# The last 256 rows of a Mamba block with FFN taken as two blocks of 128, two banks for the FFN before them, and pairwise copies of scan states

## The chip, the cores and the metric

The kernel runs on one core of one Trainium2 chip. Its time is device microseconds from launch to end, as the median of several runs. The core has TensorE (PE, with its weight loads as PEld), VectorE (DVE), ScalarE (ACT), GpSimd (POOL) and SyncE (SP, which here only starts DMAs). Each engine works through its own list of instructions in order, and engines wait for each other through semaphores.

## The reference

Input x is 4 sequences of 1024 rows with 256 columns, all float32. The reference computes a state-space layer, a LayerNorm, an FFN and a second LayerNorm:

```
xz = x @ in_proj_w.T ; x_, z = split(xz)              # 512 channels each
u  = silu(depthwise_conv4(x_) + conv_b)
dt, B, C = split(u @ x_proj_w.T, [16, 16, 16])
delta = softplus(dt @ dt_proj_w.T + 2 * dt_proj_b)
state[l] = exp(delta[l] * A) * state[l-1] + delta[l] * B[l] * u[l]      # 512 channels x 16 states
y = sum_n state[l, :, n] * C[l, n] + u * D
x1  = layernorm(x + (y * silu(z)) @ out_proj_w.T)
out = layernorm(x1 + relu(x1 @ w1 + b1) @ w2 + b2)    # width 1024
```

## The kernel before

**Units and slots.** The 4096 rows are cut into 8 units of 512 rows; two units make one sequence. A unit has 64 slots. Channels lie on partitions, in four blocks of 128. In slots 0 to 31 of a unit channel blocks 0 and 1 go through the 16 states, in slots 32 to 63 blocks 2 and 3; one slot is one channel block of one state (128 x 512), one *step* is two slots. In the last unit it is otherwise: slots 0 to 31 take all four channel blocks of its first 256 rows, slots 32 to 63 those of its last 256 rows, in instructions of 256 columns. So the first 256 rows are scanned to the end at slot 32.

**A step.** POOL multiplies du by a row of B (L452, in the last unit L446: dbu). ACT makes exp(delta*A) (L555, last unit L548) in one of three PSUM banks of the ring dA. DVE scans (L752, last unit L745). Of the 16 states of a half, seven are multiplied by C on POOL (L465: gg; their scan writes h), nine on DVE (L780, last unit L774: gd; their scan writes back into dA). PE adds the products transposed into y (L855). dbu has three buffers, h and gg two, gd four. The end of a scan is kept for the next unit: for a DVE state by two one-column copies (L768), of one slot each.

**The rest of a unit.** Around the steps lie, at slots that tables at the head of the file give, the projection, convolution and silu of the next unit, its softplus (DT_ACT, DT_DVE, LN_ACT, DELTA_DVE), du (DU_GP), silu(z) (Z_ACT), and the row work of units already scanned, in pairs of row blocks (w, p) of 256 rows. The row work of a pair is: gate on DVE (L823), O projection (O_PE), copy (E1_ACT), statistics (R1_DVE, L705 and L710), eps and sign (M1_ACT), power -1/2 on POOL (POW1_GP), normalization on ACT (N1_ACT, L499 to L504), transposes (T_PE), copies x1T and x1b (T_ACT, L679 and L683), first FFN layer in four groups (F1_PE, F1_ACT), second layer (F2_PE), then the same LayerNorm again (E2, R2, M2, POW2, N2) and the store (OUT_SP, L412). The last two units take their slots from tables END_*, whose slots count from the start of the last unit; slots from 64 on lie behind its last scan. There every engine simply works through what is left, in the order of the slots, and within a slot in the order of the code.

A transpose through PE is one record of 128 columns; every other float32 matmul stands in the trace as two records, each with a weight load.

**Waits in code that the steps speak of.** ACT may write dA for slot i when slot i-3 has been used up; POOL's gg of step t waits for the second scan of t; the second FFN layer waits for all eight blocks of hid; in the last pair the transposes wait behind the second layer of the pair before it:

```
                        elif p:
                            pe.wait_ge(s_hid, WT * (2 * w + 1))
```

Of the kernel before, what the change touches and what calls it, by code (L numbers as in the profile page):

```python
# [9 lines left out]
P = 128  # L10
# [27 lines left out]
X_PE, X_ACT = (0, 0, 4, 10), (3, 4, 15, 16)  # L38
CONV_PE, U_ACT = (0, 0, 1, 1, 12, 12, 14, 15), (8, 12, 20, 24)
XD_PE, XD_ACT = (16, 23), 28  # L40
DT_PE, DT_ACT = (29, 33, 37, 41), (35, 36, 36, 38, 39, 39, 44, 44, 47, 48, 49, 49)
DT_DVE, LN_ACT, DELTA_DVE = (35, 36, 39, 41, 47, 48, 48, 49), (51, 51), (49, 49, 50, 51)
DU_GP = (52, 52, 63, 63)
FIRST_X_PE, FIRST_X_ACT = (5, 5, 7, 8), (2, 2, 3, 5)
FIRST_TAP_DVE = (0, 1, 2)
FIRST_CONV_PE, FIRST_U_ACT = (13, 14), (4, 8, 19, 24)
FIRST_DT_PE, FIRST_DT_ACT = (29, 52, 54, 59), (28, 29, 33, 28, 36, 37, 45, 45, 48, 45, 50, 53)
FIRST_DT_DVE, FIRST_LN_ACT, FIRST_DELTA_DVE = (10, 19, 23, 34, 45, 45, 59, 65), (37, 66), (36, 43, 65, 65)
FIRST_DU_GP = (22, 48, 71, 94)

XT_SP, ROWS_SP, XZ_SP = 20, 36, 40
Z_PE, Z_ACT = (25, 26, 51, 51), (30, 30, 63, 63)
LAST_Z_PE, LAST_Z_ACT = (9, 13, 24, 29), (27, 27, 35, 35)

UD_ACT, OPEN_PE, EV_ACT = (-21, 8), 3, (38, 39)
YT_PE, GATE_DVE = (35, 36), (41, 42)
ACC_VE, ACC_POOL = 1, 4

O_PE, R1_DVE, POW1_GP, N1_ACT = ((8, 9), (15, 15)), ((14, 14), (24, 29)), (16, 42), ((16, 17, 18), (42, 42, 43))
T_PE, T_ACT = (19, 38), ((27, 27, 27), (46, 46, 46))  # L60
F1_PE, F1_ACT = ((26, 28, 29, 32), (43, 43, 50, 52)), ((31, 33, 35, 36), (48, 51, 55, 57))
# [12 lines left out]
END_T_ACT = ((21, 22, 22), (43, 44, 46), (61, 76, 79), (98, 101, 104))
END_F1_PE = ((21, 21, 26, 28), (41, 43, 45, 49), (60, 64, 76, 76), (96, 97, 99, 104))
END_F1_ACT = ((24, 29, 31, 34), (48, 49, 52, 54), (69, 78, 80, 83), (99, 101, 109, 114))
END_F2_PE = ((29, 30, 31, 33), (50, 53, 58, 58), (86, 89, 92, 93), (109, 111, 117, 123))
END_E2_ACT = (41, 67, 99, 121)
END_R2_DVE = ((50, 71), (71, 75), (103, 108), (112, 116))
END_M2_ACT = (77, 79, 107, 122)  # L80
END_POW2_GP = (68, 105, 117, 119)
END_N2_ACT = ((77, 80, 83), (99, 100, 113), (109, 114, 115), (125, 125, 125))
END_OUT_SP = (63, 69, 90, 119)
# [23 lines left out]
def due_rows(s, q, tasks, end):  # L107

    found = []
    for w in (s - 2, s - 1, s):  # L110
        for p in range(2) if 0 <= w < UNITS else ():
# [45 lines left out]

def kept(t):
# [913 lines left out]
```

## Time and profile before

| | |
|---|---|
| median of 3 runs | 1000.89 us (1000.86 to 1002.07) |
| profiled execution, its own time | 1000.79 us |
| its span, first to last instruction | 998.6 us |
| POOL, DVE, PE, ACT busy | 92%, 90%, 88%, 82% |
| mean granted TensorE clock | 0.954 of 2.4 GHz |

The profiled execution is 2.19 us longer than its span, for what lies around the first and last instruction. A busy share is an average over stretches with different limits; the rows below are by stretch. In a timeline row the two numbers ahead are start and length in us. Lengths overlap a little from one instruction to the next on the same engine, so that costs are best read from start to start.

### The profile page before, as it was taken

Reading aid. Unit: us, or ns where it says so; the run is one execution under the profiler, and the core shown is the slowest. Engines: PE = TensorE matmul, PEld = TensorE weight load, DVE = VectorE, ACT = ScalarE, POOL = GpSimd, SP = SyncE. Lnnn points to the kernel's source line nnn. Section 1 sums busy time; section 2 is a strip of 40 time slices with the busy share of each in tenths; the row PEclk is TensorE's granted clock in tenths of the full one; section 3 lists DMA queues with packets and bytes.
Section 4 is the critical chain, followed back from the end, with each engine's and each line's share of the span. In section 5 each row is a group of like instructions: output and inputs, shape, how many; then the busy total and the mean of one; then the engine's idle time right before and its main releaser. Section 6 shows DMA issues by size and latency. Waiting matters only on the chain. (4 is left out here: it accounts for less than half of the span.)

```text
span 998.6 us, 14509 instructions
## 1 busy us (share of the span) xinstructions
PE 873.8 (88%) x4410; PEld 638.8 (64%) x4410; DVE 901.4 (90%) x1298; ACT 816.5 (82%) x1488; POOL 919.9 (92%) x447
## 2 busy tenths in 40 slices
PE   7398558997999989998999979999899977779896
PEld 3155445676766766676765867677766766657785
DVE  3589999999999999999999999999999999999940
ACT  3887768889689987899698997899798996689744
POOL 2599999999999999999999999999999999999910
PEclk9598779999999999999999999999999999799999
DMA  7345545455445544545444535455445553333200
GB/s 229 118 141 181 175 127 167 153 169 168 147 136 183 176 148 148 184 162 170 148 157 154 199 127 178 150 171 176 156 135 166 161 165 91 82 75 80 72 11 32
DMA packets 87580, 143.96 MB, mean 144 GB/s; under 512 B 11088, under 2 KB 24912, under 8 KB 87504
## 3 DMA queue, kind: packets, MB, share of 16 engines
q1 hardware_dynamic: 87232, 142.53, 44.6%
q8 instruction: 35, 0.57, 0.2%
q10 hardware_dynamic: 272, 0.52, 0.1%
q14 instruction: 41, 0.34, 0.1%
HBM read 138.30 MB, written 4.72 MB: 143 GB/s over the span
## 5 line engine op out<-in xcount | busy, mean ns | idle before, releaser
L452 POOL TENSOR_TENSOR dbu<-du,bbc 128x1024 f32<-128x1024 f32 x224 | 531.1, 2424 | 0.3
L555 ACT ACTIVATE dA<-delta,A 128x512 f32<-128x512 f32 x448 | 299.0, 684 | 73.6 <-DVE gd L780 62.7
L465 POOL TENSOR_TENSOR gg<-h,cbc 128x1024 f32<-128x1024 f32 x112 | 270.5, 2415 | 6.1 <-DVE h L752 3.5
L855 PE MATMUL y<-ident,gd 128*128 128x128 f32 x1152 | 172.2, 280 | 20.2 <-DVE gd L780 19.6
L752 DVE TENSOR_TENSOR_SCAN dA<-dA,dbu 128x512 f32<-128x512 f32 x144 | 170.1, 1214 | 6.2 <-POOL dbu L452 3.0
L855 PEld LDWEIGHTS y<-ident,gd 128*128 128x128 f32 x1152 | 138.9, 145 | 50.3 <-DVE gd L780 28.1
L780 DVE TENSOR_TENSOR gd<-dA,cbc 128x512 f32<-128x512 f32 x252 | 165.0, 677 | 0.0
L844 PE MATMUL pb<-x1T,w 128*128 128x256 f32 x416 | 109.1, 408 | 37.2 <-ACT hid L689 31.6
L752 DVE TENSOR_TENSOR_SCAN h<-dA,dbu 128x512 f32<-128x512 f32 x112 | 133.0, 1209 | 9.5 <-ACT dA L555 9.3
L752 DVE TENSOR_TENSOR_SCAN dA<-dA,state,dbu 128x512 f32<-128x512 f32 x108 | 134.0, 1273 | 4.4 <-ACT dA L555 2.5
L855 PE MATMUL y<-ident,gg 128*128 128x128 f32 x896 | 119.9, 278 | 1.1 <-POOL gg L465 1.1
L844 PEld LDWEIGHTS pb<-x1T,w 128*128 128x128 f32 x416 | 80.5, 202 | 60.9 <-ACT hid L689 40.9
L855 PEld LDWEIGHTS y<-ident,gg 128*128 128x128 f32 x896 | 104.5, 144 | 13.1 <-issue 10.8
L844 PE MATMUL pb<-w,hid 128*128 128x256 f32 x480 | 110.6, 381 | 1.4 <-issue 1.0
L752 DVE TENSOR_TENSOR_SCAN h<-dA,state,dbu 128x512 f32<-128x512 f32 x84 | 104.6, 1269 | 5.3 <-ACT dA L555 5.3
L844 PEld LDWEIGHTS pb<-w,hid 128*128 128x128 f32 x480 | 88.3, 190 | 17.7 <-ACT hid L689 5.6
L446 POOL TENSOR_TENSOR dbu<-du,bbc 128x1024 f32<-128x1024 f32 x32 | 75.1, 2368 | 0.1
L548 ACT ACTIVATE dA<-delta,A 128x256 f32<-128x256 f32 x128 | 54.4, 465 | 19.1 <-DVE gd L774 18.2
L555 ACT ACT_TABLE_LOAD x49 | 62.9, 1283 | 0.9
L479 POOL TENSOR_TENSOR du<-delta,u 128x512 f32<-128x512 f32 x32 | 40.9, 1327 | 21.4 <-DVE delta L811 21.4
L844 PE MATMUL pb<-woT,zg 128*128 128x256 f32 x240 | 56.9, 380 | 0.8 <-DVE zg L823 0.8
L844 PE MATMUL pc<-xs,diagW 128*128 128x512 f32 x112 | 51.5, 592 | 0.0
(151 smaller groups left out, 1357.2 us busy)
## 6 DMA issues: line engine op xcount, KB each, us to landing
bbc<-bc_rows SPq DMA_DIRECT2D x224, 256.0 KB, 3.7
cbc<-bc_rows SPq DMA_DIRECT2D x224, 256.0 KB, 3.5
xT<-in_xT SPq DMA_DIRECT2D x8, 512.0 KB, 5.3
xz<-in_xT SPq DMA_DIRECT2D x8, 512.0 KB, 5.1
out<-y SPq DMA_DIRECT2D x16, 256.0 KB, 2.5
bbc<-bc_rows SPq DMA_DIRECT2D x32, 128.0 KB, 3.2
cbc<-bc_rows SPq DMA_DIRECT2D x32, 128.0 KB, 3.2
w<-in_w SPq DMA_DIRECT2D x2, 1024.0 KB, 8.5
```

Of the source, the lines that this page charges most:

```text
L446: nc.gpsimd.tensor_tensor(dbu[:, t % DB_RING, :].rearrange("p (a l) -> p a l", a=KT), du[:, at:at + 2, :, half * HL:(half + 1) * HL].rearr ...
L452: nc.gpsimd.tensor_tensor(dbu[:, t % DB_RING, :].rearrange("p (a l) -> p a l", a=2), du[:, slot_of(s, 2 * half)], bbc[:, t % B_RING, :].un ...
L465: nc.gpsimd.tensor_tensor(gg[:, j % GG_RING, :].rearrange("p (a l) -> p a l", a=parts), h[:, j % H_RING, :].rearrange("p (a l) -> p a l", ...
L479: nc.gpsimd.tensor_tensor(du[:, at, c % 2, :], delta[:, at, c % 2, :], u[:, at, c % 2, :], ALU.mult).then_inc(s_du, 1)
L548: step = nc.scalar.activation(dA[:, i % DA_RING, a * HL:(a + 1) * HL], delta[:, slot_of(s, k), a, half * HL:(half + 1) * HL], ACT.Exp, sca ...
L555: nc.scalar.activation(dA[:, i % DA_RING, :], delta[:, slot_of(s, k), b, :], ACT.Exp, scale=A[:, k, n:n + 1]).then_inc(s_da, 1)
L752: nc.vector.tensor_tensor_scan(out, a0, d0, 0.0 if first else state[:, KT * n + k:KT * n + k + 1], ALU.mult, ALU.add).then_inc(s_scan, 1)
L780: nc.vector.tensor_tensor(gd[:, j % GD_RING, :], dA[:, i % DA_RING, :], cbc[:, t % C_RING, :], ALU.mult).then_inc(s_cd, 1)
L844: return nc.tensor.matmul(out, lhsT, rhs, start=start, stop=stop)
L855: step = nc.tensor.matmul(y[:, at[0], at[1]:at[1] + P], src[:, a * width + tb * P:a * width + (tb + 1) * P], ident[:], start=fresh, stop=T ...
```

## The change

Six things change.

1. The pair (7, 1), the last 256 rows, no longer goes through the pair code. Its two row blocks t = 0 and 1 have lists of their own (FIN_*), with instructions of half the columns: projection of block t into a bank of its own, copy of 256 columns, one bn_stats and one bn_aggr, powers of one column, normalization, two transposes, x1T and x1b of 128 columns, first FFN layer in two groups of four blocks with 128 moving columns, second layer, second LayerNorm, and a store of 128 KB each.
2. The first FFN layer of both pairs of unit 6 and of pair (7, 0) alternates between two banks; for unit 6 the second bank is pa.
3. Ends of states of DVE steps in units 0, 2, 4 and 6 are copied by one instruction of two columns where the two dA banks of the step lie side by side, which is two steps of three. The copy then stands behind the product of the first slot, and ACT waits for it before it writes that bank anew.
4. The tables of all other work are new too: most entries move by 0 to 4 slots. Of those that move further, silu(z) of the last unit goes from slots 27, 27, 35, 35 to 20, 20, 29, 40; R2 of pair (6, 0) from 50 and 71 to 76 and 79; the first LayerNorm of pair (7, 0) from slots 52 to 58 to slots 62 to 70; its first FFN group from 60 to 66; softplus work on DVE from 35, 36, 39, 41, 47, 48, 48, 49 to 38, 40, 40, 41, 46, 48, 49, 49.
5. PE adds DVE products one slot later and POOL products one slot earlier (ACC_VE, ACC_POOL).
6. The wait quoted above is gone: the transposes of the last rows stand in the list behind the second layer of pair (7, 0), and have banks of their own.

```diff
-DT_PE, DT_ACT = (29, 33, 37, 41), (35, 36, 36, 38, 39, 39, 44, 44, 47, 48, 49, 49)
-DT_DVE, LN_ACT, DELTA_DVE = (35, 36, 39, 41, 47, 48, 48, 49), (51, 51), (49, 49, 50, 51)
-FIRST_DT_PE, FIRST_DT_ACT = (29, 52, 54, 59), (28, 29, 33, 28, 36, 37, 45, 45, 48, 45, 50, 53)
+DT_PE, DT_ACT = (29, 33, 37, 42), (33, 35, 38, 39, 39, 40, 44, 44, 44, 47, 48, 48)
+DT_DVE, LN_ACT, DELTA_DVE = (38, 40, 40, 41, 46, 48, 49, 49), (51, 51), (49, 49, 50, 51)
+FIRST_DT_PE, FIRST_DT_ACT = (23, 32, 33, 55), (33, 33, 41, 44, 49, 53, 58, 60, 61, 61, 62, 63)
...
-LAST_Z_PE, LAST_Z_ACT = (9, 13, 24, 29), (27, 27, 35, 35)
-UD_ACT, OPEN_PE, EV_ACT = (-21, 8), 3, (38, 39)
-ACC_VE, ACC_POOL = 1, 4
+LAST_Z_PE, LAST_Z_ACT = (0, 16, 21, 21), (20, 20, 29, 40)
+UD_ACT, OPEN_PE, EV_ACT = (-8, 4), 3, (39, 40)
+ACC_VE, ACC_POOL = 2, 3
...
-END_R1_DVE = ((13, 14), (18, 20), (48, 48), (91, 98))
-END_POW1_GP = (19, 32, 55, 102)
-END_T_PE = (17, 37, 57, 94)
-END_F1_PE = ((21, 21, 26, 28), (41, 43, 45, 49), (60, 64, 76, 76), (96, 97, 99, 104))
-END_F2_PE = ((29, 30, 31, 33), (50, 53, 58, 58), (86, 89, 92, 93), (109, 111, 117, 123))
-END_R2_DVE = ((50, 71), (71, 75), (103, 108), (112, 116))
+END_R1_DVE = ((16, 17), (18, 21), (52, 54))
+END_POW1_GP = (22, 30, 65)
+END_T_PE = (22, 37, 63)
+END_F1_PE = ((25, 29, 30, 32), (44, 47, 47, 47), (66, 71, 77, 77))
+END_F2_PE = ((33, 33, 33, 33), (51, 53, 58, 62), (80, 80, 84, 87))
+END_R2_DVE = ((76, 79), (81, 83), (106, 117))
...
+FIN_O_PE = (75, 77)
+FIN_T_PE = (88, 95)
+FIN_T_ACT = (101, 101)
+FIN_F1_PE = (105, 107, 107, 110)
+FIN_F1_ACT = (104, 105, 109, 111)
+FIN_F2_PE = (121, 124)
...
+            elif neighbours(t):
+                if b:
+                    k, low = KT * n + 2 * half, (i - 1) % DA_RING
+                    nc.vector.tensor_copy(state[:, k:k + 2].unsqueeze(2),
+                                          dA[:, low:low + 2, L - 1:L]).then_inc(s_save, 1)
...
+    for t in due_final(s, q, FIN_R1_DVE):
+        dve.wait_ge(s_fe1, t + 1)
+        nc.vector.bn_stats(fstats[:, t, :], x1[:, 1, t, :]).then_inc(s_fst1, 1)
+        dve.wait_ge(s_fst1, t + 1)
+        nc.vector.bn_aggr(fmv[:, t, :], fstats[:, t, :]).then_inc(s_fvar1, 1)
...
+    for part in due_final(s, q, FIN_F1_PE):
+        t, g = divmod(part, 2)
+        pe.wait_ge(s_fx1T, t + 1)
+        pe.wait_ge(s_hid, WT * (2 * LAST + 1))
+        for a in range(4):
+            for c in range(MT):
+                at = (4 * g + a) * P
+                last = mm(final_bank("f1", part)[:, a * P:(a + 1) * P], w1[:, c, at:at + P],
+                          x1T[:, c, t * P:(t + 1) * P], c == 0, c == MT - 1)
+        last.then_inc(s_ff1, 1)
```

## Rows read from the trace of the kernel before

**Rows 1.** Windows: busy us of each engine by stretch, then clock and DMA.
```profile
60.00:836.00 776.00, 706.92 (x3600) 511.65 (x3598) 748.64 (x1018) 666.91 (x1156) 775.18 (x364) 0.97 0.50 160
836.00:957.00 121.00, 96.49 (x563) 81.76 (x561) 118.01 (x223) 90.98 (x219) 112.58 (x53) 0.92 0.27 71
```
**Rows 2.** Waits, us, times, longest: DVE, from 836 to 957.
```profile
DVE h L745 <- ACT dA L548: 1.8, 2, 1.4
DVE dA L745 <- ACT dA L548: 1.0, 2, 0.5
```
**Rows 3.** Timeline of POOL: first gg, then two in unit 3.
```profile
44.97 2.36 POOL L465 TENSOR_TENSOR gg<-h,cbc 128x1024 f32<-128x1024 f32 x1 [1.51 <-DVE h L752]
...
450.09 2.41 POOL L465 TENSOR_TENSOR gg<-h,cbc 128x1024 f32<-128x1024 f32 x1
...
481.68 2.46 POOL L465 TENSOR_TENSOR gg<-h,cbc 128x1024 f32<-128x1024 f32 x1
```
**Rows 4.** Timeline of DVE in unit 3, around slots 37 and 53.
```profile
448.70 1.27 DVE L752 TENSOR_TENSOR_SCAN h<-dA,state,dbu 128x512 f32<-128x512 f32 x1
...
478.84 2.44 DVE L752 TENSOR_TENSOR_SCAN h<-dA,state,dbu 128x512 f32<-128x512 f32 x2
```
**Rows 5.** Timeline of ACT during the first softplus.
```profile
38.41 0.63 ACT L630 ACTIVATE sp_t<-sp_t 128x512 f32<-128x512 f32 x1
38.94 0.58 ACT L626 ACTIVATE sp_t<-pc 128x512 f32<-128x512 f32 x1
...
40.51 0.62 ACT L630 ACTIVATE sp_t<-sp_t 128x512 f32<-128x512 f32 x1
41.17 0.69 ACT L633 ACTIVATE pc<-sp_t,one 128x512 f32<-128x512 f32 x1
```
**Rows 6.** Timeline of ACT: silu(z) of the last unit, second half.
```profile
902.92 1.28 ACT L616 ACT_TABLE_LOAD   x1
...
906.62 1.67 ACT L548 ACTIVATE dA<-delta,A 128x256 f32<-128x256 f32 x4
```
**Rows 7.** Timeline of DVE at the end of the last unit.
```profile
932.53 0.73 DVE L705 BATCH_NORM_STATS2 stats<-y 128x6 f32<-128x256 f32 x2
933.17 1.38 DVE L745 TENSOR_TENSOR_SCAN dA<-dA,state,dbu 128x256 f32<-128x256 f32 x2
...
952.69 2.68 DVE L745 TENSOR_TENSOR_SCAN dA<-dA,state,dbu 128x256 f32<-128x256 f32 x4 [0.53 <-ACT dA L548]
955.28 1.27 DVE L774 TENSOR_TENSOR gd<-dA,cbc 128x512 f32<-128x512 f32 x2
```
**Rows 8.** Timeline of PE behind the last scan.
```profile
957.10 1.25 PE L844 MATMUL pc<-x1T,w 128*128 128x256 f32 x5
...
958.83 1.04 PE L965 MATMUL dA<-ident,yT 128*128 128x128 f32 x8
959.70 1.89 PE L844 MATMUL pa<-x1T,w 128*128 128x256 f32 x8
961.43 1.89 PE L844 MATMUL pc<-x1T,w 128*128 128x256 f32 x8
...
975.68 1.99 PE L844 MATMUL pc<-x1T,w 128*128 128x256 f32 x8 [0.69 <-ACT x1T L679]
...
983.88 3.69 PE L844 MATMUL pb<-w,hid 128*128 128x256 f32 x16 [1.02 <-issue]
```
**Rows 9.** Timeline of PEld: loads of 128 and of 48 columns.
```profile
17.80 0.19 PEld L844 LDWEIGHTS y<-xs,diagW 128*128 128x128 f32 x1 [0.24 <-issue]
...
19.74 0.12 PEld L844 LDWEIGHTS pa<-u,xpT 128*48 128x48 f32 x1 [0.31 <-issue]
```
**Rows 10.** Timeline of ACT, DVE and POOL: the last LayerNorm.
```profile
991.50 0.60 ACT L656 ACTIVATE y<-pb 128x512 f32<-128x512 f32 x1 [6.74 <-PE pb L1030]
992.13 0.75 DVE L705 BATCH_NORM_STATS2 stats<-y 128x6 f32<-128x256 f32 x2 [14.94 <-ACT y L656]
...
994.90 1.09 ACT L504 ACTIVATE y<-y,nm,rs 128x256 f32<-128x256 f32 x2
```

More of the change, by code:

```diff
@@ L110, in due_rows @@
     for w in (s - 2, s - 1, s):
[L111 removed]
+        for p in range(1 if w == LAST else 2) if 0 <= w < UNITS else ():
             if w < LAST - 1:
@@ L122, in convolved, with due_final @@
     return KT * v + c + 1 - TAP_TILES
+def due_final(s, q, tasks):
+    return [part for part, slot in enumerate(tasks) if QS * (s - LAST) + q == slot]
 def single(tasks):
@@ L155, in keeps_state, with neighbours @@
     return s % 2 == 0 or (s == LAST and half == 0)
+def neighbours(t):
+    return t // SPU < LAST and 2 * t % DA_RING < DA_RING - 1
 def kept(t):
@@ L165 @@
     of_pool, of_own = KEPT[-1] if KEPT else (0, 0)
-    KEPT.append((of_pool + (keeps_state(step) and on_pool(step)), of_own + 2 * (keeps_state(step) and not on_pool(step))))
+    copies = 1 if neighbours(step) else 2
+    KEPT.append((of_pool + (keeps_state(step) and on_pool(step)),
+                 of_own + copies * (keeps_state(step) and not on_pool(step))))
 def build(nc, x_d, xT_d, winT_d, convw_d, convb_d, xpT_d, dtT_d, alog_d, dskip_d, woT_d, w1_d, b1_d, w2_d,
@@ L313, in build @@
         s_y2 = sem("s_y2")
+        s_fo = sem("s_fo")
+        s_fe1 = sem("s_fe1")
+        s_fst1 = sem("s_fst1")
+        s_fvar1 = sem("s_fvar1")
+        s_feps1 = sem("s_feps1")
+        s_frs1 = sem("s_frs1")
+        s_fnm1 = sem("s_fnm1")
+        s_fx1 = sem("s_fx1")
+        s_ftp = sem("s_ftp")
+        s_fx1T = sem("s_fx1T")
+        s_fx1b = sem("s_fx1b")
+        s_ff1 = sem("s_ff1")
+        s_fhid = sem("s_fhid")
+        s_ff2 = sem("s_ff2")
+        s_fe2 = sem("s_fe2")
+        s_fst2 = sem("s_fst2")
+        s_fvar2 = sem("s_fvar2")
+        s_feps2 = sem("s_feps2")
+        s_frs2 = sem("s_frs2")
+        s_fnm2 = sem("s_fnm2")
+        s_fy2 = sem("s_fy2")
         s_out = [sem(f"s_out{i}") for i in range(2)]
@@ new lines, in _ @@
+                    for t in due_final(s, q, FIN_N1_ACT):
+                        act.wait_ge(s_frs1, t + 1)
+                        nc.scalar.activation(nm1[:, 1, t:t + 1], nm1[:, 1, t:t + 1], ACT.Copy,
+                                             scale=rs1[:, 1, t:t + 1]).then_inc(s_fnm1, 1)
+                        act.wait_ge(s_fnm1, t + 1)
+                        normalize(x1[:, 1], nm1[:, 1], rs1[:, 1], s_fx1, t)
+                    for t in due_final(s, q, FIN_T_ACT):
+                        act.wait_ge(s_ftp, t + 1)
+                        act.wait_ge(s_f2, 2 * LAST + 1)
+                        turned = final_bank("turn", t)
+                        nc.scalar.activation(x1T[:, :, t * P:(t + 1) * P],
+                                             turned[:, 0:DM].rearrange("p (c l) -> p c l", c=MT),
+                                             ACT.Copy).then_inc(s_fx1T, 1)
+                        for c in range(MT):
+                            nc.scalar.activation(x1b[:, c, t * P:(t + 1) * P], turned[:, c * P:(c + 1) * P],
+                                                 ACT.Identity, bias=b2[:, c:c + 1]).then_inc(s_fx1b, 1)
@@ new lines, in _ @@
+                    for part in due_final(s, q, FIN_F1_ACT):
+                        t, g = divmod(part, 2)
+                        act.wait_ge(s_ff1, part + 1)
+                        for a in range(4):
+                            f = 4 * g + a
+                            nc.scalar.activation(hid[:, f, t * P:(t + 1) * P],
+                                                 final_bank("f1", part)[:, a * P:(a + 1) * P],
+                                                 ACT.Relu, bias=b1[:, f:f + 1]).then_inc(s_fhid, 1)
@@ L700, in _ @@
+                    for t in due_final(s, q, FIN_N2_ACT):
+                        act.wait_ge(s_frs2, t + 1)
+                        nc.scalar.activation(nm2[:, 1, t:t + 1], nm2[:, 1, t:t + 1], ACT.Copy,
+                                             scale=rs2[:, 1, t:t + 1]).then_inc(s_fnm2, 1)
+                        act.wait_ge(s_fnm2, t + 1)
+                        normalize(y2[:, 1], nm2[:, 1], rs2[:, 1], s_fy2, t)
         @block.vector
@@ L858, in add_rows, with project, project_rest @@
                 return step
+            def project(out, w, at, groups=range(KT)):
+                for c in groups:
+                    mm(out, zg[:, c, at:at + P], woT[:, c, :], c == 0, False)
+            def project_rest(out, w, at):
+                for a in range(MT):
+                    last = nc.tensor.matmul(out[:, a * P:(a + 1) * P], xz[:, w % 2, a, at:at + P], ident[:],
+                                            start=False, stop=a == MT - 1, is_transpose=True)
+                return last
             pe.wait_ge(s_const, 4)
```

185 lines of the change are left out of this document (127 added, 58 removed).

## The prediction

> **What bounds the kernel now.** First the windows. From 60 to 836 us, the stretch of the whole units, POOL is busy 775.18 of 776.00 us and DVE 748.64 [rows 1]: POOL sets the pace, DVE has 3.5% of slack. From 836 to 957, the last unit, it is the other way round: DVE 118.01 of 121.00, POOL 112.58 [rows 1]. Then the waits of DVE in the last unit: 1.8 us in two and 1.0 us in two, all for exponentials from ACT [rows 2]. So the last unit ends when DVE is through with its list. Last the timelines behind the last scan. The last product of a scan ends at 956.55, PE's additions of it at 957.10, and from there PE's starts follow each other without a break except for 0.69 us before the first FFN layer of the last pair and 1.02 us before the second [rows 7, 8]. PE therefore bounds the time from 957.1 to 991.5. What then follows until 998.6 is one chain through ACT, DVE, POOL, ACT and a store [rows 10]. I read the change against these four stretches: POOL, DVE, PE, last chain.
>
> **The start: +0.3 us.** Up to the first du the lists keep their work; ACT only takes softplus block by block instead of two blocks interleaved. The first du waits on DVE in both cases. Behind it, blocks 2 and 3 now run one after the other as well. An ACT instruction that needs nothing from the one before starts 0.10 us before its end (38.94 against 38.41 + 0.63), a dependent one 0.04 us behind it (41.17 against 40.51 + 0.62) [rows 5]. Two more instructions become dependent: 2 x 0.14 = 0.28 us, by which the first exponential, the first scan and the first gg are later, and POOL already waits for that scan, 1.51 us [rows 3]. Bounds: 0 if the wait for PE ahead of it hides the loss; 0.8 if the second gg loses as much again.
>
> **The whole units: 0.** POOL's instructions are the same in number and size, so its 775 us stay unless it has to wait. Where is it near to that? A gg starts once DVE has done the second scan of its step. In unit 3 the gg at 450.09 starts 0.12 us behind its scan's end (448.70 + 1.27) and the one at 481.68 0.40 us behind (478.84 + 2.44) [rows 3, 4]; Units 2 to 6 repeat both within 0.2 us. The first place lies at slots 36 to 40. The two softplus instructions that DVE had ahead of it (slots 35 and 36) now lie behind it: some 1.2 us of relief. The second lies at slot 53, and by then DVE has done the same instructions in both versions, minus a few state copies. POW1 and POW2 come earlier on POOL, which delays gg more than the scans. So I see no new wait. The 48 copies that go (18 DVE steps in each of 4 units, two thirds of them) are worth nothing here: DVE is not the bound, and POOL hides them. Nor does ACT's added wait cost: the bank comes free one product and one copy later than one of its halves did, and two exponentials lie ahead of DVE. Bounds: nothing below, since POOL is full; above, 0.4 us of margin in six units, see the rivals.
>
> **The last unit, on DVE: -2.0 us.** The statistics of pair (6, 0), at slot 50, go behind the last scan: 933.17 - 932.53 = 0.64 us [rows 7]. One bn_aggr pair of unit 5 moves into the unit before, about 0.14. The last step's scans waited 0.53 us for an exponential [rows 7]: ACT stood in its list at the x1T copy of pair (7, 0), behind PE. That copy is now at slot 70, and ACT has nothing ahead of the exponential that waits for PE: -0.53. The switches to silu and back: ACT makes no exponential for 906.62 - 902.92 = 3.70 us in a pair of z blocks [rows 6]; with one block it is one instruction less, about 0.5. Against the break and one exponential of a slot (half of 1.67, 0.84 [rows 6]), DVE has three scans of 1.34 in hand and often a pair of products of 1.27: 4.0 to 5.3 us [rows 7]. Before, the two breaks let it wait 0.5 (half of the 1.0) and 1.4 us [rows 2]. By the same count I put the three new breaks at 0.6 (slot 20, a pair, other ACT work before it), 0.4 (slot 29) and 0.2 (slot 40): 1.2 against 1.9, so -0.7. Sum: 0.64 + 0.14 + 0.53 + 0.7 = 2.0. POW1 of (7, 0) leaves POOL ahead of its last dbu, so that POOL isn't in the way. Bounds: if each break costs as much as the worst of before, 3 x 1.4 = 4.2 against 1.9, it is -1.3 + 2.3 = +1.0; if none costs anything, -1.3 - 1.9 = -3.2.
>
> **PE behind the last scan: +0.2 us.** The list from the last additions on was: F1 of (7, 0) three groups, yT, two projections, F2, four transposes, F1, F2. A group of 8 records at 256 columns is 961.43 - 959.70 = 1.73 us, 0.216 a record; 8 transposes of 128 columns are 959.70 - 958.83 = 0.87, 0.109 each [rows 8]. Now all four groups of F1 (7, 0) stand behind the additions: +1.73. The first layer of the last rows is 64 records of 128 columns instead of 32 of 256. At 0.109 that is 6.97 against 6.92 us: no change. Of the idle times, the 0.69 before F1 shrinks by some 0.37: two transposes of the other block (2 x 0.109) and a copy of half the columns (0.15 less) cover it. The 1.02 before F2 goes, since block 0's hid is finished while PE works on block 1: an ACT instruction of 128 columns takes less than one of 256, 1.67 / 4 = 0.42 us [rows 6], so four take less than 1.7 against PE's 1.75 for the group: hidden even at the bound. The list before was 34.40 us long, 957.10 to 991.50 [rows 8, 10]; now 34.4 + 1.73 - 0.37 - 1.02 = 34.7, less some 0.1 of small gaps: 34.6.
>
> The Trainium skill ("TensorE: Matmul & The Clock Gate", Back-to-back issue gap) speaks against narrow matmuls: in a stream with weight loads the spacing is set by both, 81 ns at 128 columns where the columns alone would give 56. No run here shows that for these records, whereas the transposes, each with its own load, keep 0.109 us [rows 8]. As an estimate by that page's ratio, 64 records would cost 0.158 instead of 0.109 us each, 3.1 us more.
>
> **The last chain: -1.3 us.** It ran from 991.50 to 998.6 on a pair. For one block, by halves of [rows 10] as an estimate: the copy of 512 columns, 0.60, becomes one of 256, near 0.45 (four of 256 take 1.67 [rows 6]); of two bn_stats in 0.75 us one goes, 0.34; two normalizations in 1.09 become one, 0.5 less; one bn_aggr and one one-column shift less, 0.1 and 0.2. Together 0.15 + 0.34 + 0.5 + 0.3 = 1.3. Bounds: 0.8, if the small ones cost no start of their own, and 1.6 with a shorter store; the store of half the size I leave at its time.
>
> **Sum.** 0.3 + 0 - 2.0 + 0.2 - 1.3 = -2.8. From the profiled execution's span of 998.6 us that leads to 995.8, and from its own time, 1000.79, to 998.0. The median of the runs, 1000.89, is 0.1 above it: 998.1. I give 998.2, since ACT's list behind the scans is tight at two places (hid of (7, 0) is ready about 1 us before PE needs it).
>
> **The rivals.** (a) Only the tail is gained: the third silu break costs DVE as much as the worst of before. Against my -2.0 for that unit it could come to +1.0, 3.0 more; half of it is likely: 999.7 to 1001.2. For it speaks that other ACT work (state copies, hid, x1b) falls between; against it, that the first break of before cost only 0.5 [rows 2]. (b) Narrow records are bound by their weight load. The mean PEld of these matmuls looks long, but 128 columns take 0.19 and 48 take 0.12 us [rows 9]: 0.07 for 80 columns, 0.11 for 128, so that a load fits under 0.109. If nothing is saved by narrowness, 64 x (0.216 - 0.109) = +6.9, to 1005; half of that, 1001.6. (c) The other side, slower: POOL waits at slot 56. From the point at which DVE gets more than 0.40 us later there [rows 3, 4], every further us is lost in each of six units; 1.2 us late, as when ACT's logarithms or the new z slots leave DVE idle once between slots 35 and 53, gives 6 x 0.8 = 4.8: 1003. Against it: DVE's own work up to slot 53 is the same, and over the whole units it has 27 us idle [rows 1]. (d) More than forecast: the start's POOL waits shrink with the new order and DVE never waits: 996.5.
>
> **How the numbers follow.** Forecast 0.52, (a) 0.20, (b) 0.06, (c) 0.12, (d) 0.10. 0.2% is 2.0 us, about what a measurement of this kernel can tell from no change: 998.9 and 1002.9 are the limits. The forecast lies only 0.7 inside, so a quarter of its share and most of (a) count as the same. Faster 0.50, same 0.35, slower 0.15. Range: 996.4 (just below (d)) to 1002.0, which holds (a) and the mild form of (b) and leaves out the rest of (b) and (c).
>
> **What would show it.** Right: POOL busy over 775 us between 60 and 836 again, last scan product ending near 954.9, PE from its last addition to the last record 34.6 us, last copy to end of span near 5.8 us. An F1 group of the last rows longer than 1.8 us for 16 records shows (b); gg waits of POOL in every unit show (c); DVE waits for exponentials over 2 us in the last unit show (a).

## The result and the profile after

The changed kernel takes 1011.23 us (median of 4 runs, 1007.78 to 1011.95) against 1001.48 (4 runs, 1000.86 to 1002.27): ratio 1.0091, 95% interval 1.0077 to 1.0105. It is 9 to 10 us slower: the medians differ by 9.75 us, the ratio stands for 9.1. 998.2 was forecast and the range ended at 1002.0. The profiled execution took 1011.95 us, its span is 1010.0, 11.4 more than before.

Windows of the changed kernel: length, busy us of PE, PEld, DVE, ACT and POOL, clock, DMA share, GB/s.

```profile
60.00:836.00 776.00, 703.43 (x3547) 509.44 (x3547) 731.59 (x958) 660.86 (x1140) 764.20 (x359) 0.95 0.50 159
836.00:970.00 134.00, 107.36 (x616) 90.06 (x616) 130.69 (x232) 101.43 (x236) 125.95 (x59) 0.94 0.27 77
```

Against [rows 1] POOL is busy 11 us less in the stretch in which it was full, with five instructions fewer. It hasn't less to do, it waits. Its waits from 60 to 840 us in the changed kernel (us in total, times, longest), 11.8 us together:

```profile
POOL dbu L510 <- DMA bbc<-bc_rows: 4.9, 5, 1.3
POOL rs L530 <- ACT rs L561: 3.7, 6, 0.7
POOL du L545 <- DVE delta L934: 3.2, 5, 1.1
```

The same view of the kernel before has one row:

```profile
POOL gg L465 <- DVE h L752: 0.5, 1, 0.5
```

The timeline of POOL gives the length of a unit. The first dbu of unit 2 and of the last unit, before:

```profile
267.36 2.39 POOL L452 TENSOR_TENSOR dbu<-du,bbc 128x1024 f32<-128x1024 f32 x1
...
838.60 2.38 POOL L446 TENSOR_TENSOR dbu<-du,bbc 128x1024 f32<-128x1024 f32 x1
```

and after:

```profile
270.18 2.37 POOL L510 TENSOR_TENSOR dbu<-du,bbc 128x1024 f32<-128x1024 f32 x1
...
852.07 2.36 POOL L504 TENSOR_TENSOR dbu<-du,bbc 128x1024 f32<-128x1024 f32 x1
```

Five units took 571.2 us, 114.25 each, and now take 581.9, 116.38 each: 10.7 us more. This *mean unit* is the measure in all experiments below. The other stretches of the 11.4 us: the first dbu starts 2.0 us later (38.49 against 36.50), from it to unit 2 another 0.8 are lost, the last unit gains 0.5, and behind the last scans (968.34 in place of 955.37) 1.6 us are gained: the tail does what it was to do.

Where the waits come from can be read in unit 3. First SP, which issues the rows of B and C (L433) and the stores (L467) in one list:

```profile
438.92 0.32 SPq L433 DMA_DIRECT2D cbc<-bc_rows  x1
443.78 0.39 SPq L467 DMA_DIRECT2D out<-y  x1
444.21 0.47 SPq L433 DMA_DIRECT2D bbc<-bc_rows  x1
444.73 0.46 SPq L433 DMA_DIRECT2D cbc<-bc_rows  x1
```

Then POOL:

```profile
444.72 0.69 POOL L530 TENSOR_TENSOR rs<-rs,mhalf 128x2 f32<-128x2 f32 x1 [0.54 <-ACT rs L561]
445.38 2.37 POOL L510 TENSOR_TENSOR dbu<-du,bbc 128x1024 f32<-128x1024 f32 x1
448.70 2.36 POOL L510 TENSOR_TENSOR dbu<-du,bbc 128x1024 f32<-128x1024 f32 x1 [0.96 <-DMA bbc<-bc_rows]
...
481.90 2.50 POOL L545 TENSOR_TENSOR du<-delta,u 128x512 f32<-128x512 f32 x2 [0.66 <-DVE delta L934]
```

SP issues nothing between 439.2 and 443.8, because the store of a pair (slot 93, before 103) stands at the head of its list until ACT has normalized; the loads behind it leave in a bunch, and POOL gets a row of B 0.96 us late. The third row of the waits, du, leads back through ACT. Its timeline:

```profile
477.00 0.84 ACT L757 ACTIVATE hid<-pb,b 128x256 f32<-128x256 f32 x2 [1.44 <-PE pb L977]
477.73 1.30 ACT L623 ACTIVATE dA<-delta,A 128x512 f32<-128x512 f32 x2
479.05 1.28 ACT L711 ACT_TABLE_LOAD   x1
```

and that of DVE:

```profile
481.07 0.75 DVE L934 SCALAR_TENSOR_TENSOR delta<-pa,ln,delta 128x512 f32<-128x512 f32 x1 [1.37 <-ACT pa L711]
```

ACT stands 1.44 us for the first FFN group of the second pair (*turned*, that is transposed on PE, at slot 43, before 38), its logarithms are late, DVE's delta is late by 1.37 and POOL's du by 0.66.

PE's row for that group, and the windows around it, show a second part of this that the place of the turn alone does not tell:

```profile
473.21 3.75 PE L977 MATMUL pb<-x1T,w 128*128 128x256 f32 x8 [3.52 <-ACT x1b L751]
```

```profile
469.00:473.20 4.20, 0.66 (x4) 0.44 (x5) 4.20 (x5) 3.61 (x8) 4.20 (x3) 0.81 0.62 222
473.20:477.00 3.80, 3.79 (x10) 2.98 (x11) 3.80 (x5) 2.33 (x4) 3.80 (x3) 0.50 0.39 94
```

PE had stood 3.52 us for the late turn and its copies, the granted clock fell to 0.50 (1.2 GHz), and the eight records took 3.75 us where they take 1.89 at 1.00. At 1.89 the group would have ended at 475.1, ahead of the 475.56 from which ACT stood for it, so by this estimate all of the 1.44 us is the price of the slow clock behind the idle time. The same group takes 3.75 us in each of five units (240, 357, 473, 589 and 706 us), behind 3.4 to 3.5 us of idle time. The kernel before has its fall of the clock at the third group of the pair instead, at 475.58 in this unit (2.41 us behind 3.06 idle), and POOL does not wait there.

Behind the last scans, PE and then the last chain, after:

```profile
970.07 1.89 PE L977 MATMUL pa<-x1T,w 128*128 128x256 f32 x8
...
989.95 2.05 PE L977 MATMUL pa<-x1T,w 128*128 128x128 f32 x16 [0.25 <-ACT x1T L797]
991.84 1.95 PE L977 MATMUL pc<-x1T,w 128*128 128x128 f32 x16
993.62 3.74 PE L977 MATMUL dA<-x1T,w 128*128 128x128 f32 x32
997.20 3.62 PE L977 MATMUL pb<-w,hid 128*128 128x256 f32 x16
...
1004.75 0.38 ACT L774 ACTIVATE y<-y 128x256 f32<-128x256 f32 x1 [0.60 <-PE y L1201]
```

PE's list is 1004.71 - 970.07 = 34.6 us long (34.40 before), the last chain 1010.0 - 1004.75 = 5.25 (7.1 before).

### The profile page after: what moved, and what is told of

It reads as the page before. It is cut to its first block and busy times, and to the rows that moved or that the text cites. A ratio compares the mean times of both kernels' runs of the same rounds, so it can differ in the third digit from the quotient of the medians.

```text
span 1010.0 us, 14595 instructions
## 1 busy us (share of the span) xinstructions
PE 882.3 (87%) x4442; PEld 646.7 (64%) x4442; DVE 897.8 (89%) x1250; ACT 823.8 (82%) x1507; POOL 921.3 (91%) x449
## 5 line engine op out<-in xcount | busy, mean ns | idle before, releaser
L523 POOL TENSOR_TENSOR gg<-h,cbc 128x1024 f32<-128x1024 f32 x112 | 265.6, 2371 | 3.9 <-DVE h L870 2.9
L988 PE MATMUL y<-ident,gd 128*128 128x128 f32 x1152 | 164.0, 283 | 12.8 <-DVE gd L903 10.6
L988 PE MATMUL y<-ident,gg 128*128 128x128 f32 x896 | 123.4, 283 | 14.7 <-POOL gg L523 14.5
L988 PEld LDWEIGHTS y<-ident,gg 128*128 128x128 f32 x896 | 107.8, 147 | 35.7 <-POOL gg L523 22.0
L977 PE MATMUL pb<-w,hid 128*128 128x256 f32 x464 | 106.4, 380 | 0.6 <-ACT hid L757 0.6
L977 PEld LDWEIGHTS pb<-w,hid 128*128 128x128 f32 x464 | 85.9, 190 | 17.7 <-ACT hid L757 4.7
L977 PEld LDWEIGHTS pb<-woT,zg 128*128 128x128 f32 x240 | 43.6, 191 | 21.8 <-DVE zg L946 11.9
```

The lines of the kernel that those rows point to most:

```text
L523: nc.gpsimd.tensor_tensor(gg[:, j % GG_RING, :].rearrange("p (a l) -> p a l", a=parts), h[:, j % H_RING, :].rearrange("p (a l) -> p a l", ...
L977: return nc.tensor.matmul(out, lhsT, rhs, start=start, stop=stop)
L988: step = nc.tensor.matmul(y[:, at[0], at[1]:at[1] + P], src[:, a * width + tb * P:a * width + (tb + 1) * P], ident[:], start=fresh, stop=T ...
```

## The experiments

All ratios are to the kernel before, run beside it on the same chip (medians 1001.46 to 1002.27 there). "Mean unit" is worked out from POOL's first dbu of units 2 and 7 as above, in one trace of each kernel. The kernel before and eight kernels with its lists for whole units, or one number of them changed, read 114.18 to 114.42, so that 0.25 us is about what this measure can tell apart.

**Pairwise copies alone** (before_pairs), put into the kernel before:

```diff
+                            elif neighbours(t):
+                                if b:
+                                    nc.vector.tensor_copy(state[:, k:k + 2].unsqueeze(2), dA[:, low:low + 2, L - 1:L])
```

> The kernel before with one part of the change alone: ends of states copied in pairs, with ACT's wait for the copy. Theory A (POOL's three new waits per unit are the loss): no POOL wait comes of this, whole-unit period stays at 114.2 us, time within 0.2% of before. Theory B (the copy holds up ACT: in the changed kernel ACT waited 26.0 us in total for it, and DVE then for ACT): period 115 to 116 us, 4 to 8 us slower.

1001.52 us, ratio 0.9998 (0.9989 to 1.0008). The copies cost nothing and bring nothing there.

**Store put back** (out_later), in the changed kernel:

```diff
-POW2_GP, N2_ACT, OUT_SP = (79, 95), ((78, 92, 94), (106, 117, 124)), (93, 122)
+POW2_GP, N2_ACT, OUT_SP = (79, 95), ((78, 92, 94), (106, 117, 124)), (103, 123)
```

> The changed kernel with the two stores of a pair back at slots 103 and 123 (instead of 93 and 122), nothing else. Theory A: SP no longer stands at the store while rows of B are due, POOL's waits for bbc (4.9 us in units 2 to 6 and 1.7 in the last) go, the period of units 2 to 6 falls from 116.4 to 115.4, the time by 5 to 6.5 us, to 1005 to 1006. Theory C (the period is set by DVE or ACT, and POOL's waits only show it): the wait at du or at the power grows by as much, period 116.4, time 1010 to 1012.

1004.97 us, ratio 1.0028 (1.0016 to 1.0040): 6.3 us of the loss go with the two numbers of one table. POOL's waits from 60 to 840 us then are

```profile
POOL rs L530 <- ACT rs L561: 3.9, 6, 0.7
POOL du L545 <- DVE delta L934: 3.1, 5, 0.9
```

so the wait for the load is gone, the others are as they were; mean unit 115.38, which is 5.0 us in five units.

**All three moved back** (three_later): the store, the power at slot 39 in place of 33, the third du at 63 in place of 55.

```diff
-DU_GP = (52, 52, 55, 63)
+DU_GP = (52, 52, 63, 63)
-... POW1_GP ... = ... (21, 33) ...
+... POW1_GP ... = ... (21, 39) ...
```

> The changed kernel with three things back: stores at 103 and 123, the power -1/2 of the second pair at POOL's slot 39 instead of 33 (42 before), third du at slot 63 instead of 55. Theory A: POOL waits for nothing in units 2 to 6, period 114.2 us, time 1011.2 - 11.7 = 998 to 1001 us. Theory B or C: period stays above 115.5, time above 1005.

1008.83 us, ratio 1.0069 (1.0052 to 1.0085), mean unit 116.14, 4 us slower than the store alone. My theory that POOL's named waits add up, and can be taken off one by one, falls here. Its waits:

```profile
POOL gg L523 <- DVE h L870: 6.9, 12, 0.9
POOL du L545 <- DVE delta L934: 4.4, 6, 1.0
```

No wait for the power is left, and 6.9 us at gg are new.

**Store and power** (out_pow), du as changed:

> The changed kernel with the store back at slot 103 and the power of the second pair's first LayerNorm at slot 39 in place of 33; du stays where the change put it (52, 52, 55, 63). It is the run with all three moved without its move of du. If that run's loss came from du (third at 63 in place of 55), this takes 1005.0 - 3.9 = about 1001 us with periods near 114.9; if the power is what only trades one wait for another, POOL stands at gg for what it no longer stands at the power, and it takes 1005 to 1009 us.

1005.53 us, ratio 1.0046 (1.0031 to 1.0061), mean unit 115.29. That is the second case expected. The power only trades one wait for another (3.1 us in six at gg), and the further loss of the run before, 0.85 us a unit, was the move of du.

**Second pair turned earlier** (chain_early), on top of the store:

```diff
-N1_ACT = ((23, 23, 24), (39, 43, 45));  T_PE, T_ACT = (19, 43), ((27, 27, 28), (47, 47, 47))
+N1_ACT = ((23, 23, 24), (39, 41, 42));  T_PE, T_ACT = (19, 40), ((27, 27, 28), (45, 45, 46))
```

> The changed kernel with the store of the first pair back at slot 103, and the x1 chain of the second pair some two slots earlier: normalize parts at 39, 41, 42 in place of 39, 43, 45, the turn on PE at 40 in place of 43, its evacuation at 45, 45, 46 in place of 47. Theory (POOL's sum of waits sets the units; du stands for delta because ACT stood for the first FFN product, which PE turned too late): against the same kernel with the store alone put back (1005.0 us, periods 114.8 to 115.8) POOL's wait for delta goes (3.1 us in five), about 1002 us, periods 114.8 to 115.0. Rival (the wait only changes its name: another hand-over comes last): 1004 to 1006 us and a wait of the same size at gg or dbu.

1002.35 us, ratio 1.0013 (1.0000 to 1.0025), as expected. The wait for delta is gone, mean unit 114.84:

```profile
POOL rs L530 <- ACT rs L561: 3.5, 6, 0.7
POOL gg L523 <- DVE h L870: 0.5, 1, 0.5
```

By the medians 8.9 of the 9.8 us (1011.23 against 1001.48) have been undone with these two edits. By the mean unit it is 7.7 of 10.7 (5.0 and 2.7): some 3 us of the five units' loss are still there. That the median stands only 0.9 us above the kernel before comes of what is shorter elsewhere: 1.6 us behind the last scan (41.66 against 43.23), and in this trace 2.1 in the last unit (114.71 against 116.77). The edit moved the normalization, the turn and its copies together. In unit 3 of this trace the first FFN group follows other work at a granted clock of 1.00, takes 1.97 us (466.62), and ACT's 1.44 us are gone. Place and clock changed together; no run separates them.

**And the power at 37** (chain_early_pow):

> As the one before, and the power of the second pair's first LayerNorm at slot 37 in place of 33 on POOL. Theory of POOL's sum: its wait for ACT goes too (3.9 us in six), periods 114.2 to 114.4 as in the kernel before, about 998 us. Rival (the wait changes its name, as in the run with all three moved, 1008.8 us): 1002 to 1008 us, with POOL waits of 0.5 us a unit or more at gg.

1002.40 us, ratio 1.0006 (0.9997 to 1.0016), mean unit 114.91: the wait changed its name, as in the run with all three. Now it can be followed. DVE, unit 3, around slot 28:

```profile
440.59 0.69 DVE L903 TENSOR_TENSOR gd<-dA,cbc 128x512 f32<-128x512 f32 x1 [1.28 <-PE y L988]
```

and POOL 7 us later:

```profile
447.53 2.35 POOL L523 TENSOR_TENSOR gg<-h,cbc 128x1024 f32<-128x1024 f32 x1 [0.68 <-DVE h L870]
```

DVE waits for a gd buffer that PE has not yet added up: z products and the first FFN group (slots 23, 24; before 25, 26) stand ahead of the additions.

**And the first FFN group at 26** (f1_later):

```diff
-F1_PE, ... = ((24, 28, 29, 32), ...
+F1_PE, ... = ((26, 28, 29, 32), ...
```

> The kernel with the store back, the earlier x1 chain and the power at slot 37, and besides the first group of the first pair's FFN layer on PE at slot 26, as before the change, in place of 24. Theory (PE, not DVE's own work, makes DVE late): at slot 23 PE now has the two z products of the next unit (1.9 us each) and at 24 this group (1.9 us); the additions of gd stand behind both, DVE waits 1.3 us a unit for its gd buffer, reaches the scan of slot 33 late, and POOL then stands at gg (3.7 us in seven). With the group at 26 DVE's wait for PE's additions (7.4 us in six) shrinks to under 2 us, POOL's wait at gg goes, the periods are 114.2 to 114.4 instead of 114.6 to 115.4, and the kernel takes about 999 us (998.0 to 1000.5). Rival (DVE's later place on its list is of its own making: statistics, FIN of softplus at 38 and 40): the wait for PE may go, but gg still waits and the time stays at 1002 to 1003 us.

1002.34 us, ratio 1.0012 (1.0001 to 1.0023), mean unit 114.76. DVE's waits in this run, 60 to 840 us:

```profile
DVE dA L870 <- ACT dA L623: 11.2, 18, 1.0
DVE dA L870 <- POOL dbu L510: 8.2, 9, 1.8
...
DVE gd L903 <- PE y L988: 0.2, 1, 0.2
```

The wait for PE fell from 7.4 to 0.2 us, the one for exponentials rose by about as much (4.2 to 11.2): I put that down to ACT being late as well, behind its switch to silu at slot 29, so that DVE comes late to that gg by two ways and I had removed one. The next run was to show it and did not.

**And the z blocks as before** (z_later): Z_PE 25, 26, 51, 51, Z_ACT 30, 30, 63, 63.

> The changed kernel with the store back, the earlier x1 chain, the power at 37, the first FFN group at 26, and besides the z blocks where they were before the change (PE 25, 26, 51, 51 in place of 23, 23, 53, 57; ACT 30 in place of 29). In the run without this DVE waited 0.9 and 0.5 us for exponentials right behind the switch to silu and back, and POOL 0.4 us at the gg behind them. Theory: a later switch lets DVE reach that gg in time, periods 114.2 to 114.4, about 1000 us (999.0 to 1001.0). Rival (the switch costs DVE the same wherever it stands): 1002 to 1003 us with the same wait at gg.

1031.18 us, ratio 1.0308 (1.0284 to 1.0331), mean unit 119.70. Both theories missed. POOL's waits:

```profile
POOL gg L523 <- DVE h L870: 23.0, 11, 3.5
POOL dbu L510 <- DVE dA L870: 5.5, 6, 1.0
```

The slots of before, put among lists that moved, are far worse than either set as a whole. What stands behind what in this kernel I did not follow further.

**Copies and PE's additions, in the changed lists** (chain_single, chain_acc), each on top of chain_early:

```diff
-    return t // SPU < LAST and 2 * t % DA_RING < DA_RING - 1
+    return False
```

> The changed kernel with the store back and the earlier x1 chain (1002.35 us), and besides the ends of states copied one by one, as before. In the kernel before, pairing them changed nothing. Theory (harmless here too: ACT's wait for the copy, 23 us in all, lies ahead of exponentials that DVE needs later): 1002.3 us, periods 114.8. Rival (in these lists the later start of the exponentials is what makes DVE late at the gg of slot 33 and at slot 53): periods 114.2 to 114.4, about 1000 us.

1002.58 us, ratio 1.0012 (0.9998 to 1.0025), mean unit 114.86: the copies are harmless here too.

```diff
-ACC_VE, ACC_POOL = 2, 3
+ACC_VE, ACC_POOL = 1, 4
```

> The changed kernel with the store back and the earlier x1 chain (1002.35 us), and besides PE's additions where they were before the change: of DVE's products one slot earlier (1 in place of 2), of POOL's one slot later (4 in place of 3). Theory: DVE's wait for PE's additions (7.0 us in six) shrinks to under 2, but POOL's own wait at the power (3.5 us in six) stays, and the time stays within 1 us of 1002.3. Rival (PE's place is what holds DVE back): periods 114.2 to 114.4, about 1000 us.

1022.40 us, ratio 1.0206 (1.0187 to 1.0224), mean unit 118.4. DVE's wait for PE's additions went as expected, but I had given the time 1 us of room and it took 20:

```profile
POOL gg L523 <- DVE h L870: 13.4, 6, 3.1
POOL rs L530 <- ACT rs L561: 6.9, 6, 1.3
```

**One number in the kernel before** (before_out: OUT_SP 103 to 100; before_pow: POW1_GP 42 to 36).

> The kernel before with one number changed: the store of the first pair of a unit at slot 100 in place of 103, so that it stands one slot ahead of the normalization that it needs (101), as in the changed kernel (93 against 94). Theory (SP stands at the store, its row loads behind it go out late, and POOL's dbu waits for a load of bbc): POOL waits for DMA of bbc in every unit from the second on, 0.5 to 1.2 us each, and the kernel takes 1004 to 1008 us. Rival (SP has rows enough in hand here, and the wait needs the other moves too): 1001.5 to 1002.2 us, no wait of POOL for a load.

> The kernel before with one number changed: the power of the second pair's first LayerNorm at slot 36 in place of 42 on POOL, two slots behind ACT's shift of the variance (34), as in the changed kernel (33 against 31). Theory of POOL's sum: POOL, which runs ahead of ACT, stands 0.4 to 0.7 us for it in each of six units, 1004 to 1006 us. Rival (only a symptom: POOL stands at gg 0.1 us behind the scan anyway, so that standing earlier changes little): 1001.5 to 1003 us.

1001.58 us, ratio 0.9993 (0.9983 to 1.0004), and 1001.85, ratio 0.9997 (0.9988 to 1.0006). Neither move costs anything there, and POOL waits for no load. SP's own waits for a normalization tell why the store is cheap in one case and dear in the other. Before, before_out, and the changed kernel, 60 to 840 us:

```profile
SPq L412 <- ACT y L504: 7.8, 5, 1.6
```

```profile
SPq L412 <- ACT y L504: 13.3, 5, 3.1
```

```profile
SPq L467 <- ACT y L570: 33.3, 9, 4.6
```

Where SP stands up to 3.1 us, the rows of B and C are far enough ahead. With the store back in the changed kernel it stands 13.3 us in 5 as well, 3.0 at most, and POOL waits for no load. At 4.6 us the cover is used up. So in these kernels the limit lies between the two; where exactly wasn't measured.

**The new tail alone** (tail_only), in the kernel before; the pair ahead, (7, 0), took its places of the changed kernel with it.

```diff
-END_T_PE = (17, 37, 57, 94)
+END_T_PE = (17, 37, 63)
+FIN_T_PE = (88, 95)          # and the other FIN lists as in the change
```

> The kernel before with the new end alone: the last 256 rows as two blocks, and the new slots of pair (7, 0); all tables for whole units, the slots of unit 6's pairs, the single FFN bank there and the single copies stay as before (one normalization of (7, 0) at slot 69 instead of 70). By the changed kernel's trace the last chain is 5.25 us instead of 7.1, PE's list behind the last additions 34.64 instead of 34.40, and the last exponential no longer waits behind x1T, 0.5: together -2.1 us, 998.8 to 999.6 us. If the end is worth nothing by itself: 1000.9 to 1001.5.

1004.33 us, ratio 1.0020 (1.0007 to 1.0033): some 2 us slower where 2 faster were expected, a miss. PE:

```profile
955.61 1.06 PE L1133 MATMUL pb<-ident,x 128*128 128x128 f32 x4
956.46 1.06 PE L988 MATMUL y<-ident,gd 128*128 128x128 f32 x4
958.75 1.99 PE L977 MATMUL pa<-x1T,w 128*128 128x256 f32 x8 [1.22 <-ACT x1T L747]
```

The last scans end at 954.06, but PE starts its list 4.7 us behind them, not 1.7 as in [rows 7, 8]. Turning pair (7, 0) at slot 63 had put its transposes, and ACT's copy of them, among the last additions of y.

**Mended** (mended_tail): pair (7, 0) keeps its places of before up to the first FFN group.

```diff
-END_T_PE = (17, 37, 63)
+END_T_PE = (17, 37, 57)      # and O, E1, R1, M1, POW1, N1, T, F1 of this pair likewise
```

> The kernel before with the new tail for the last pair alone (state ends copied one by one, every list of the whole units as before); beside the run in which the pair ahead of it took its list places from the changed kernel, that pair now keeps its places of before as far as the evacuation of its first FFN product. Theory (the tail is worth what the prediction said, and the run before this one lost 3 us because the pair ahead was turned only behind the last additions, so that PE stood 1.2 us for x1T and started its list 4.7 us after the last scan): PE turns that pair some 8 us ahead of the last additions and has a first group of 8 records behind it, the list behind the additions is 34.6 - 1.7 = 32.9 us, the scans end near 954.1 and the kernel takes about 954.1 + 1.7 + 32.9 + 5.3 + 2.2 = 996.2 us (995.5 to 998). Rival (the narrow row blocks bring nothing, what is gained at the last chain is lost at the start of the list): 1000 to 1002 us.

1000.61 us, ratio 0.9995 (0.9986 to 1.0005). That is the number of the rival and 4.4 us above the theory. PE's list behind the additions is indeed shorter, 958.70 to 992.2, 33.5 us, but the last scans, at 956.97, are no earlier than before once the start of this execution, 1.6 us later, is taken off: I had taken the 954.1 of the run before for a gain of the tail. From there to the end it takes 41.6 us, before 43.2. Of what is missing there a part shows on ACT:

```profile
990.43 0.38 ACT L774 ACTIVATE y<-pb 128x256 f32<-128x256 f32 x1 [2.86 <-DMA out<-y]
```

The copy of block 0 waits for a store that stands on SP behind another.

**Store order on SP** (mended_out):

```diff
-END_OUT_SP = (63, 69, 67)
+END_OUT_SP = (62, 67, 67)
```

> The kernel before with the new tail, with one more mend: the last store of pair (6, 1) is listed on SP ahead of the store of pair (7, 0) (slots 62, 67, 67 as in the changed kernel), not behind it (63, 69, 67). In the run without this, the copy of the last FFN product of block 0 stood 2.9 us for that store and block 1's copy came 1.2 us after PE had ended. Theory: the copy follows PE at once, the last chain starts 0.04 us behind PE; 1.2 us are gained against 1000.6: 999.4 us (998.5 to 1000.2). Rival (ACT's own order holds block 1's copy behind block 0's normalization anyway): 1000.6 us.

999.65 us, ratio 0.9980 (0.9969 to 0.9992), 1.0 gained where 1.2 were expected. The intervals of the two ratios overlap; the traces place it: from the last scan's end to the end of the span it now takes 40.55 us, 1.1 less.

**Second LayerNorms of unit 6 behind the scans** (mended_all):

```diff
-END_R2_DVE = ((50, 71), (71, 75), (106, 117))
+END_R2_DVE = ((76, 79), (81, 83), (106, 117))   # M2, POW2, N2 likewise
```

> As the one before, and the second LayerNorms of the pairs (6, 0) and (6, 1) take their places from the changed kernel: the statistics of (6, 0) go behind the last scans (slot 76 in place of 50). It is the first term of the prediction's sum for the last unit by itself. Theory: DVE is the bound there, so 0.64 us are gained, 998.8 us (998.0 to 999.6), last scans 0.6 us earlier. Rival (what is taken out of DVE's list turns into a wait for POOL or ACT): the same as the run before within 0.2 us, or slower by up to 1 us if ACT's second LayerNorms of both pairs now stand in the way of the last pair's chain.

998.43 us (8 runs, 996.80 to 999.86), ratio 0.9970 (0.9957 to 0.9982), mean unit 114.18. This kernel, the new tail on the lists of before, beats both. That its last step brought 0.6 us at the last scans, as expected, is not shown: the intervals with and without it overlap, and from first dbu to last scan the last unit takes 115.79 us with it and 115.78 without.

**Three silu breaks in the last unit** (three_breaks), on top of it:

```diff
-LAST_Z_PE, LAST_Z_ACT = (9, 13, 24, 29), (27, 27, 35, 35)
+LAST_Z_PE, LAST_Z_ACT = (0, 16, 21, 21), (20, 20, 29, 40)
```

> The kernel before with the mended tail and the second LayerNorms of the last unit moved (998.4 us), and besides the z blocks of the last unit where the changed kernel has them: three switches to silu and back (slots 20, 29, 40) in place of two (27, 35). It prices by itself the term of -0.7 us of the prediction. Prediction as on record: DVE's waits for exponentials in the last unit fall from 1.9 to 1.2 us, 0.7 us faster, 997.7. What the changed kernel's own trace suggests (2.8 us of such waits with three breaks, 2.8 before with two, of which 0.5 at the end belong to something else): no change, 998.4 (998.0 to 998.8). Rival (a) of the prediction: a third break costs as the worst of before, 1 to 2 us slower, 999.5 to 1000.5. The waits of DVE between 836 and 960 us decide if the medians do not.

1004.15 us, ratio 1.0029 (1.0016 to 1.0041), 5.7 slower than mended_all and worse than every case named. DVE's waits from 836 to 970 us:

```profile
DVE h L863 <- ACT dA L616: 6.1, 4, 3.1
...
DVE dA L863 <- ACT dA L616: 1.2, 1, 1.2
```

7.3 us for exponentials, where mended_all has 1.5 + 0.9 = 2.4. The changed kernel has the same breaks and loses 2.8 with them, so this is no price of a break by itself: it comes of these slots among lists made for others. Which neighbour it is was not followed.

## Why the prediction was wrong, point by point

**The start: +0.3.** The first gg waits 1.75 us after, 1.51 in [rows 3]: +0.24, right. The first dbu is 2 us later all the same. That isn't the order's doing. The first matmuls, before and after:

```profile
6.91 1.98 PE L844 MATMUL pa<-xT,winT 128*128 128x512 f32 x4 [1.29 <-DMA winT<-in_winT]
```

```profile
7.33 3.67 PE L977 MATMUL pa<-xT,winT 128*128 128x512 f32 x4 [1.71 <-DMA winT<-in_winT]
```

Four records took 3.67 instead of 1.98 us. out_later and chain_early, with the same start lists, have their first dbu at 36.1 us like the kernel before, mended_all at 38.0. before_out and before_pow, with the start lists of before, have the late start too. It falls on kernels of either list, so the mean unit is a better measure than one span. The 0.8 us between the first dbu and unit 2 were not followed.

**The whole units: 0. This is the step that failed**, by 2.1 us in each of five units. The description of the change, in which most entries move by 0 to 4 slots, had already left out the moves that mattered: its list of larger ones lacks the store of the first pair (103 to 93), the power (42 to 33), the turn (38 to 43) and the third du (63 to 55). Two things in this step failed. "POW1 and POW2 come earlier on POOL, which delays gg more than the scans. So I see no new wait" asked only what the power delays, not whether its input would be there: POOL stands for ACT in all six units. And of the store on SP, moved from 103 to 93, nothing was said at all; it cost 5.0 us in the five units (6.3 by the medians), the largest part. The turn of the second pair (du by way of PE, ACT and DVE, with the granted clock at 0.50 for its first FFN group) cost 2.7 (2.6 by the medians). Together 7.7 of the 10.7 us, shown by undoing them; by the medians 8.9 of 9.8, but those take in the start and the last unit, which vary from trace to trace. The prediction had no term for a clock that falls at a new place. Of the power the runs show that taking its wait away gains nothing, since POOL then stands at the gg behind it. What keeps the mean unit at 114.84, 0.4 to 0.7 us above the kernels with the lists of before, is not settled: the copies aren't it, PE's place of the first FFN group and ACT's switch to silu both lead there, and two moves back to the old slots made it much worse.

I had taken POOL's 775 of 776 us as a cover ("POOL hides them"). A full engine hides work of others, but it also has no slack at all for inputs that come late, and each short wait is lost whole.

**Rival (c)** had this side with the right kind of mechanism, POOL waiting once a unit for something DVE or ACT is late with, and a price of 0.8 us a unit; it was three waits, 2.1 together, at other instructions. Its chance of 0.12 and the end of the range at 1002.0 were too low, because the tables of all five engines moved and I examined a few places of them.

**Copies: 0.** Right, in both sets of lists.

**The last unit: -2.0.** From its first dbu to the last scan's end it takes 968.34 - 852.07 = 116.27 us, before 955.37 - 838.60 = 116.77: -0.5. The term for silu breaks, -0.7, came to nothing in this trace: DVE waits 2.3 + 0.5 us for exponentials, [rows 2] have 1.8 + 1.0. A wait of POOL for a row of B, 1.7 us, is new here as well. But one trace doesn't size this stretch. Ten kernels with these tables for the last unit take 114.2 to 116.9 us for it, four with those of before 115.6 to 117.0; in four of the ten (chain_early, chain_single, out_pow, three_later; 114.2 to 114.9 us) DVE's waits are 0.8 or 0.9 + 0.5, and the forecast of -2.0 is near. Why the same tables come out at either length is open. The gain of 0.64 from the statistics that went behind the scans is not shown either way: mended_all and mended_out, with and without that move, have the same last unit.

**PE behind the last scan: 34.6.** Measured 34.6, for the reasons given: one idle time is left, 0.25 us before the first layer, where 0.32 were counted. Rival (b) is refuted: 16 records of 128 columns take 993.62 - 991.84 = 1.78 us, 0.111 each, the half of 0.216. The estimate by the Trainium skill ("TensorE: Matmul & The Clock Gate", Back-to-back issue gap), with loads setting the spacing of narrow matmuls, doesn't hold for these float32 records: it gave 0.158 us.

**The last chain: 5.8.** Measured 5.25, so -1.85 in place of -1.3. 0.4 of the difference is the smaller store, left at its time in the sum: from the end of the last normalization to the end of the span it takes 2.2 us (1007.81 to 1010.0), before 2.6 (995.99 to 998.6). In all the tail gave 1.6 us in the changed kernel, against 1.1 forecast, and 2.7 in mended_out (40.55 us from the last scan's end against 43.23).

## What to carry to other kernels

Where one engine is full and works through a list written out by hand, check for every entry that moved whether its input is there at its new place, and by the time at which the engine really comes there: POOL at slot 33 stood for what ACT does at slot 31, so slot numbers in the right order are no proof. Take the queue that issues DMAs as an engine of its own: a store that waited at its head held every load behind it. Look also at the granted clock where PE has come to stand: here a group of eight records took twice its time behind 3.5 us of idle PE, and the wait appeared on POOL, three engines on. And lists that were ordered together are to be changed together; a table or two put back into the other set cost anything from nothing to 29 us (z_later against f1_later), and the new tail lost 2 us or gained 3 on the lists of before, depending on the places of the pair ahead of it, of the stores and of the second LayerNorms of unit 6.

## What the runs showed of the hardware that was not expected

Float32 records of 128 columns with a load each run at 0.111 us (granted clock 1.00), hardly more than the 0.109 of the transposes.

The first product behind the warm-up (18 records on an identity from 1.5 to 5.6 us; the product is four records of 512 columns) took 1.98 us in 9 of the 19 profiles of this study and 3.3 to 3.8 in the other 10. PE had been idle 1.01 to 1.72 us ahead of it in the 9 and 0.95 to 2.14 in the 10, so the idle time doesn't decide, and the granted clock of the stretch reads 1.00 in the kernel before (7.0 to 8.7 us) and in the changed kernel (7.4 to 10.8) alike. Of the 10 only mended_all shows a low clock there (0.50 from 8.0 to 10.25 us), yet all of them take 1.7 to 1.9 times as long as the 9, where the groups at 0.50 above took twice theirs. What decides stays open. The first dbu starts at 36.1 to 36.8 us in the 9 and at 37.6 to 38.5 in the 10.
